# Four attention layers on one core: another order of work at the first layer's batch end, and another way to normalise the last quarter

**Profiler page.** One profiled execution on the slowest core, in us unless ns is written; L12 is line 12 of the kernel. 1 busy time (PEld: TensorE's weight loads), 2 busy tenths in 40 slices (PEclk: granted clock), 3 DMA queues, 4 the chain that ended last, 5 costly groups with the idle time before them and its releaser, 6 DMA issues. The chain is left out here.

```text
span 6101.6 us, 78523 instructions
## 1 busy us (share of the span) xinstructions
PE 5284.8 (87%) x25344; PEld 2701.7 (44%) x25344; DVE 3759.2 (62%) x5492; ACT 2492.9 (41%) x2964; POOL 2634.6 (43%) x1373
## 2 busy tenths in 40 slices
PE   6888888888888897899999999878869989999996
PEld 3454444444444444344444444367734444344442
DVE  5746464546454542776766776557757767776773
ACT  2534343443434342243434444445514444444443
POOL 1424242424243342365555655610014655555556
PEclk7989898898989898799989999989969999998998
DMA  4223131313131210233232332133332222323230
GB/s 124 70 60 83 51 81 45 88 39 87 42 85 56 71 43 28 74 95 80 63 91 76 88 92 63 55 118 121 101 93 55 84 79 74 88 57 91 64 88 29
DMA packets 337309, 453.43 MB, mean 74 GB/s; under 512 B 65282, under 2 KB 229506, under 8 KB 336898
## 3 DMA queue, kind: packets, MB, share of 16 engines
q1 hardware_dynamic: 336898, 448.04, 26.3%
HBM read 225.59 MB, written 68.68 MB: 48 GB/s over the span
## 5 line engine op out<-in xcount | busy, mean ns | idle before, releaser
L1321 POOL TENSOR_TENSOR L_probs<-L_probs,L_edge_t 128x1024 f32<-128x1024 f32 x768 | 1876.0, 2443 | 2226.3 <-ACT L_probs L906 2207.1
L1075 DVE TENSOR_REDUCE L_max_part<-L_small 128x1 f32<-128x512 f32 x2880 | 1866.9, 684 | 1220.3 <-PE L_small L618 1187.8
L618 PE MATMUL L_small<-L_k_stack,L_q_stack 96*128 96x512 f32 (+1 forms) x2880 | 1332.4, 515 | 158.8 <-DVE L_max_part L1075 108.1
L906 ACT ACTIVATE L_probs<-L_big 128x1024 f32<-128x1024 f32 x768 | 786.2, 1024 | 1522.5 <-PE L_big L649 1521.4
L1120 DVE TENSOR_TENSOR L_probs<-L_big,L_edge_t 128x1024 f32<-128x1024 f32 x768 | 936.7, 1220 | 417.3 <-ACT L_big L906 411.1
L649 PE MATMUL L_big<-L_q_stack,L_k_stack 98*128 98x512 f32 (+1 forms) x3072 | 1004.5, 440 | 140.7 <-DVE L_probs L1120 62.4
L618 PEld LDWEIGHTS L_small<-L_k_stack,L_q_stack 96*128 96x128 f32 (+1 forms) x2880 | 552.1, 201 | 996.0 <-DVE L_max_part L1075 579.5
L663 PE MATMUL L_pv<-L_probs,L_v 128*32 128x512 f32 x6144 | 895.7, 657 | 0.3
L669 PE MATMUL L_rowsum<-L_probs,ones 128*32 128x512 f32 x6144 | 852.4, 628 | 0.0
L906 ACT ACTIVATE L_big<-L_big 128x1024 f32<-128x1024 f32 x768 | 782.4, 1019 | 31.1 <-PE L_big L649 30.7
L649 PEld LDWEIGHTS L_big<-L_q_stack,L_k_stack 98*128 98x128 f32 (+1 forms) x3072 | 590.8, 205 | 450.8 <-DVE L_probs L1120 160.5
(11 more groups left out here) (126 smaller groups left out, 4630.1 us busy)
## 6 DMA issues: line engine op xcount, KB each, us to landing
L_edge_t<-adj_turned SPq DMA_DIRECT2D x256, 256.0 KB, 5.1
L_q_stack<-L_split_hi SPq DMA_DIRECT2D x384, 128.0 KB, 2.4
L_k_stack<-L_split_hi SPq DMA_DIRECT2D x384, 128.0 KB, 2.5
L_adj<-in_adj SPq DMA_DIRECT2D x128, 256.0 KB, 3.0
adj_turned<-L_edge_t SPq DMA_DIRECT2D x128, 256.0 KB, 2.1
L_adj<-in_adj SPq DMA_DIRECT2D x64, 512.0 KB, 3.6
L_q_stack<-L_split_lo SPq DMA_DIRECT2D x192, 128.0 KB, 2.4
L_k_stack<-L_split_lo SPq DMA_DIRECT2D x192, 128.0 KB, 2.5
```

The costliest lines, as they stand in the source:

```text
L618: pe.matmul(tile[:, :], qs[g][0:k_max, h, c * P:(c + 1) * P], ks[g][0:k_max, h, mh * HALF:(mh + 1) * HALF], start=True, stop=True).then_in ...
L906: act.activation(out, tile[:, :], ACT.Exp).then_inc(exp_done, 1)
L1075: dve.tensor_reduce(max_part[:, h * NC + c, mh:mh + 1], tile[:, :], AX.X, ALU.max).then_inc(max_taken, 1)
L1321: pool.tensor_tensor(pr, pr, et[:, mc, None, nh * HALF:(nh + 1) * HALF].to_broadcast([P, 2, HALF]), ALU.mult).then_inc(probs_ready[0], 1)
```

**Starting point.**

| | before |
|---|---|
| time, median of 3 (range) | 6099.32 us (6096.24 to 6103.44) |
| profiled execution: its time, its span | 6103.35 us, 6101.6 us |
| busy share of the span: TensorE (PE), VectorE (DVE), ScalarE (ACT), GpSimd (POOL) | 87%, 62%, 41%, 43% |
| granted TensorE clock, mean over the span | 0.899 of full speed |
| PE, batch end of L0 (594.7 to 717.4 us, the second batch): busy before and after the first feed-forward tile | 28.72 of 44.8 us, 69.98 of 77.9 us |
| granted clock in these two parts | 0.77, 0.96 |

**Task.**

```python
# L0, per graph: normed = layernorm(hidden); q, k, v = normed @ W + b, 8 heads of 32
logits = einsum('bhnd,bhmd->bhnm', q, k) / sqrt(32) + (2 * adj - 1)
weights = softmax(logits) * (0.25 + 0.75 * adj)
weights = weights / maximum(weights.sum(-1), 1e-6)
hidden = hidden + (weights @ v) @ Wo + bo
h2 = layernorm(hidden)
out = hidden + gelu(h2 @ Wf1 + bf1) @ Wf2 + bf2
# L1: attention with a bias of log(adj + 1e-9), + x;  L2: one attention head on a masked graph
# L3: attention with a bias of log(clip(adj)), @ Wo + bo, layernorm(x + out)
```

**Change tried.** In L0, but for the last batch, the value projections of the next batch move from the end of phase 1 to between the output projections of the two halves. All 64 maxima go with the feed-forward tiles: three behind each of the 16 halves of an `f1` tile, four behind each quarter of the first `f2` tile, none behind the second, in whose midst the maxima are turned. The last quarter of every L0 batch, and of the last batch of L1 and L3, is no longer copied, sent through DMAs and multiplied by GpSimd: DVE takes the reciprocal of the whole `rowsum` (128x512) from PSUM and multiplies `pv` by it from PSUM (`normalise_last`). ScalarE's and GpSimd's work follows the new order. `norm_no` numbers the quarters that still take the old way. Left out below: new semaphores, the argument `last` in calls, and the same renumbering in two more places.

```diff
...
+        def norm_no(b, q):
+            return b * (3 if is_l0 else 4) + q
...
-        CLOSE_L0 = ([("wo", 0)] + [("max", 14)] + [("wo", 1)] + [("max", 2)] + [("ln", 0)] + [("f1", 0)] * 4
-                    + [("ln", 1)] + [("f2", 0)] + [("f1", 1)] * 4 + [("f2", 1)])
-        assert sum(n if what == "max" else {"f1": 4, "f2": 2 * HC}.get(what, 0) for what, n in CLOSE_L0) == MAX_UNITS
-        CLOSE_TILES = [item for item in CLOSE_L0 if item[0] != "max"]
-        C_TILES = len(CLOSE_TILES) if is_l0 else 2
+        F1_MAXIMA, F2_MAXIMA = 3, (4, 0)
+        CLOSE_L0 = ([("wo", 0), ("v", 0), ("v", 1), ("wo", 1), ("ln", 0)] + [("f1", 0)] * 4
+                    + [("ln", 1), ("f2", 0)] + [("f1", 1)] * 4 + [("f2", 1)])
+        assert FC * 2 * F1_MAXIMA + HC * sum(F2_MAXIMA) == MAX_UNITS
+        C_TILES = sum(what != "v" for what, _ in CLOSE_L0) if is_l0 else 2
+
+        def close_items(last):
+
+            items, tiles = [], 0
+            for what, j in CLOSE_L0:
+                if not (last and what == "v"):
+                    items.append((what, j, tiles))
+                    tiles += what != "v"
+            return items
...
                     max_rows(b + 1, 0)
-                    norm_dma(b, 3, 0)
-                    stack(b + 1, 1, 1)
-                    for part in (1, 2, 3):
-                        norm_dma(b, 3, part)
-                    stack(b + 1, 1, 2)
-                    stack(b + 1, 1, 3)
-                elif last:
-                    for part in range(4):
-                        norm_dma(b, 3, part)
+                    for h in range(1, GH):
+                        stack(b + 1, 1, h)
...
                 if mc == 0:
-                    wait_from(pe, pv_copied, (b * 4 + g * 2 + s // NC) * 2)
+                    wait_from(pe, pv_copied, norm_no(b, g * 2 + s // NC) * 2)
+                if is_l0 and (g, s) == (0, 0):
+                    wait_from(pe, last_ot_ready, b)
...
                     if g == 0 and not (first or is_l0) and s in CLOSE_STEPS:
-                        close_half(b - 1, CLOSE_STEPS.index(s))
+                        close_half(b - 1, CLOSE_STEPS.index(s), False)
...
                 sum_probs(b, g, STEPS - 2)
-                if g == 1 and not last:
+                if g == 1 and not (last or is_l0):
                     project_v(b + 1, 0)
                 attend(b, g, STEPS - 1)
                 sum_probs(b, g, STEPS - 1)
-                if g == 1 and not last:
+                if g == 1 and not (last or is_l0):
                     project_v(b + 1, 1)
-            def close_half(b, j):
-                if j == 0:
-                    pe.wait_ge(ot_ready, (b + 1) * 4)
+            def close_half(b, j, last):
+                if j == 0 and not last:
+                    pe.wait_ge(ot_ready, norm_no(b + 1, 0))
+                if j == 0 and last:
+                    pe.wait_ge(ot_ready, norm_no(b, 3))
+                if j == 1 and last:
+                    pe.wait_ge(last_ot_ready, 1)
...
-                for what, j in CLOSE_L0:
-                    if what == "max":
-                        some_maxima(j)
-                        continue
-                    if what == "wo":
-                        pe.wait_ge(ot_ready, b * 4 + 3 + j)
+                for what, j, _ in close_items(last):
+                    if what == "v":
+                        project_v(b + 1, j)
+                    elif what == "wo":
+                        if j == 0:
+                            pe.wait_ge(ot_ready, norm_no(b, 3))
+                        else:
+                            pe.wait_ge(last_ot_ready, b + 1)
...
                                 mm.then_inc(c_made, 1)
-                            some_maxima(2)
+                            some_maxima(F1_MAXIMA)
...
                                 mm.then_inc(c_made, 1)
-                            some_maxima(2)
+                            some_maxima(F2_MAXIMA[j])
+                            if (j, c) == (1, 0) and not last:
+                                turn_max(b + 1, 1)
                     if what in ("wo", "ln"):
                         mm.then_inc(c_made, 1)
-                if not last:
-                    turn_max(b + 1, 1)
...
                 elif last:
-                    close_half(b, 0)
-                    close_half(b, 1)
+                    close_half(b, 0, True)
+                    close_half(b, 1, True)
...
             def copy_pv(b, q):
-                n = b * 4 + q
-                act.wait_ge(pv_done, (n + 1) * NC)
+                n = norm_no(b, q)
+                act.wait_ge(pv_done, (b * 4 + q + 1) * NC)
...
                     exp_edge(b + 1, 0, NC - 1)
-                if g == 1 and not last:
+                if g == 1 and not (last or is_l0):
                     copy_v(b + 1, 0)
-                copy_pv(b, 2 * g + 1)
-                if g == 1 and not last:
+                if g == 0 or not (is_l0 or last):
+                    copy_pv(b, 2 * g + 1)
+                if g == 1 and not (last or is_l0):
...
-            def close_l0(b):
+            def close_l0(b, last):
                 n_f1 = 0
-                for i, (what, j) in enumerate(CLOSE_TILES):
+                for what, j, i in close_items(last):
+                    if what == "v":
+                        copy_v(b + 1, j)
+                        if j == 1:
+                            y_norm(b, 0)
+                        continue
                     t = big_slot()
-                    if what == "wo":
-                        y_norm(b, j)
                     if what in ("wo", "f2"):
+                        if last and (what, j) == ("wo", 1):
+                            y_norm(b, 0)
...
                         op.then_inc(h2_ready, 1)
+                        if j == 0:
+                            y_norm(b, 1)
...
             def recip(b, q):
-                n = b * 4 + q
+                n = norm_no(b, q)
...
+            def normalise_last(b):
+
+                dve.wait_ge(pv_done, (b * 4 + 4) * NC)
+                dve.wait_ge(sums_out, norm_no(b, 3) * DMA)
+                dve.reciprocal(sums[:, :], rowsum[:, :]).then_inc(sums_inverted, 1)
+                dve.wait_ge(sums_inverted, b + 1 if is_l0 else 1)
+                dve.tensor_tensor(ot[:, 1, HALF:N], pv[:, :], sums[:, :], ALU.mult).then_inc(last_ot_ready, 1)
...
                 if g == 1 and not last:
-                    skip_big(2)
                     if is_l0:
                         edge_factor(b + 1, 0, NC - 1)
+                    else:
+                        skip_big(2)
...
-            def add_tile(b, j, i, ready):
+            def add_tile(b, j, i, tile, ready):
                 dve.wait_ge(c_made, b * C_TILES + i + 1)
                 flat_y = y[j][:, :, :].rearrange("p c d -> p (c d)")
-                dve.tensor_tensor(flat_y, flat_y, big[i % 2][:, :], ALU.add).then_inc(ready, 1)
+                dve.tensor_tensor(flat_y, flat_y, tile[:, :], ALU.add).then_inc(ready, 1)
             def close_l0(b, last):
-                u, i = 0, 0
+                u = 0
...
-                for what, j in CLOSE_L0:
-                    if what == "max":
-                        if i == 1:
-                            some_maxima(5)
-                            recip(b, 3)
-                            some_maxima(j - 5)
-                        else:
-                            some_maxima(j)
-                        continue
+                for what, j, i in close_items(last):
+                    tile = big_slot()
                     if what == "wo":
                         dve.wait_ge(c_biased, b * 2 + j + 1)
-                        add_tile(b, j, i, y_ready)
+                        add_tile(b, j, i, tile, y_ready)
                         y_stats(b, j)
                     elif what == "f1":
-                        some_maxima(4)
+                        some_maxima(2 * F1_MAXIMA)
                     elif what == "f2":
-                        some_maxima(2 * HC)
+                        some_maxima(HC * F2_MAXIMA[j])
+                        if j == 1 and not last:
+                            negate_max(b + 1, 1)
+                            max_to_rows(b + 1, 1)
                         dve.wait_ge(out_mid, b * 2 + j + 1)
-                        add_tile(b, j, i, out_ready)
-                    i += 1
-                if not last:
-                    negate_max(b + 1, 1)
-                    max_to_rows(b + 1, 1)
+                        add_tile(b, j, i, tile, out_ready)
...
                 if is_l0:
+                    normalise_last(b)
                     close_l0(b, last)
                 elif last:
-                    recip(b, 3)
+                    normalise_last(b)
...
                 phase(b, 1, first, last)
-                if not last:
+                if not (last or is_l0):
...
                     c_rstd(b, 0)
-                    normalise(b, 3)
+                    if not last:
```

(9 more changed lines are left out.)

**Forecast.** TensorE sets the pace at an L0 batch end, through waits, then its own work. Per batch 25.5 - 20.4 + 4.5, near 10 us, 65 to 70 for seven, plus about 40 at layer ends: 105, taken as 95; 6004 us, 8 in 10 between 5975 and 6055.

**After the run.** New time over old: 0.9775, so faster.

The changed kernel takes 5963.26 us (median of 4 runs, 5957.85 to 5968.95), the kernel before 6101.38 us (median of 4, 6096.24 to 6104.14). The ratio is 0.9775, 95% interval 0.976 to 0.979: faster by 2.2%, about 138 us. The profiled execution took 5968.08 us, its span is 5966.3 us and its mean granted clock 0.915.

What follows compares the result with a forecast made beforehand.

Steps and rivals of the forecast that it cites:

- sum of 105: Whole kernel: 65 to 70 us saved over seven L0 batches plus about 40 at the last batches of L0, L1, L3.
- first stretch: L0 batch end, first value projection to first feed-forward tile: 44.8 us before, about 19 after, 25 to 26 less.
- wide reciprocal: DVE's 512-wide reciprocal in the last quarter's normalisation: estimated at about 3.2 us from widths 1 and 16.
- price in the feed-forward tiles: L0 feed-forward tiles per batch: maxima add 15 us in f1 halves, 8 in first f2 tile, second f2 tile -2.6.
- layer ends: Last batch of L0, L1 and L3: each loses most of a 14 us wait and some slow matmuls, about 40 us.
- term for the end of the batch: L0 batch end, per batch: the 2.5 us wait for the maxima and about 2 us of slow or idle starts go.
- wait for the maxima: TensorE at the L0 batch end, after the feed-forward tiles: 2.5 us of waiting per batch goes.
- about 2 of slow or idle starts: L0 batch, TensorE: about 2 us of slow or idle starts per batch go, beside the wait for the maxima.
- 73.2 us of feed-forward tiles: L0 batch end before the change: feed-forward tiles and maxima take 73.2 us, with 2.5 us of waiting named after them.
- for waits not seen: Whole kernel: allowance that lowered the expected saving from 105 to 95 us.

**Why the forecast had the direction right and the size too small.**

The forecast said 6004 us, 95 less than before, from a sum of 105; measured are 138 less, 12 us below its range.

**The main cause of the gain is the normalisation from PSUM together with what it makes room for.** Put back the old way of normalising (copies, four DMAs, a product on GpSimd) with all the rest as changed, and the kernel takes 6091.93 us, a ratio of 0.9987 to the kernel before: TensorE then waits 11.17 us between value and second output projection. With DVE's reciprocal (3.36 us) and product (0.69) the normalised quarter is ready half a us behind the first output projection (592.50 and 591.99 us in the second batch), long before the value projections end. So the 16 maxima of the first stretch, most of which had filled the old wait, could leave, and the stretch from the end of attention to the first feed-forward tile went from 44.8 to 18.3 us. No run has the new normalisation with all the rest as before, so what it gives without the new places is not shown.

**The first stretch was sized rightly.** The forecast put it at about 19 us; it is 18.3. So the stretch lost 26.5 us where the sum had 25.5, 7 us more over seven batches. The wide reciprocal was extended in a line from widths 1 and 16 to 3.2 us; it takes 3.36.

**The price in the feed-forward tiles was sized rightly.** The forecast put half an f1 tile with three maxima at 3.1 us and a quarter of the first f2 tile with four at 5.9; they take 3.24 and 5.57 (637.20 - 631.63), and the third maximum in a row waits for DVE (0.56 us), as it said. From the first feed-forward tile to the next batch its terms add 15.9 us (20.4 - 4.5). At the entry of the loop over batches and at its exit the trace has 15.5 and 15.0 more (88.9 and 88.9 instead of 73.4 and 73.9). At the five back edges, where one pass of the loop follows another, it has 10.7 to 11.6 more.

**The layer ends were sized rightly.** The forecast gave about 40 us to the last batches of L0, L1 and L3; the last of L0 gave 11.9 and what follows L0 29. The 29 is uncertain by some 10 us, for so much do profiles with the same code there differ.

**The step that failed is the term for the end of the batch.** It allowed, beside the wait for the maxima, "about 2 of slow or idle starts" and no more. The rows that it counted end with the turned maxima (and its 73.2 us of feed-forward tiles hold the 2.5 us of waiting already, which it named beside them); the way from there to the next first score it did not name. In the kernel before, TensorE stood idle there for 4.2 to 4.5 us at each of the five back edges, marked "issue" in the profile. The change ended that, five times 4.2 us or 21 in all. With the sum of 105 this makes 126 of the 135 us between the two profiles.

What filled this time is the loop's branch in TensorE's sequencer: 4.1 to 4.4 us at the back edges before, begun right behind the turned maxima, for which TensorE had waited 2.48 us with nothing left to run. In the changed kernel it takes 3.3 to 3.8 us and begins while 19 matmuls are still to run, which just cover it. The rows to see this in lay in the trace of before: the gap stood at the back edges and not at the loop's entry and exit, and the branch has rows of its own.

Three runs show that the place of the wait decides. Changing only the end of the batch in the kernel before (the turn amid the second f2 tile, that tile's eight maxima in the first stretch) took the gap away and gave 6051.96 us (ratio 0.9926). Putting the wait for the maxima back at the end of the changed kernel brought the gap back, 4.69 us idle in the second batch, at 5991.36 us. Leaving the turn last, but with its wait long met, kept the gap away, at 5952.35 us. So the loop's branch is hidden when TensorE has enough matmuls to run that wait for nothing, and it is laid bare when the body ends in an unmet wait.

**The second slip was taking 10 us off the sum** "for waits not seen". No row stood behind that allowance, and the waits that appeared (1.54 us before the first f1 tile, 0.56 at every third maximum) lay within the terms of the sum.

**The place of the value projections counts by the clock too.** Moved back to the end of the phase in the changed kernel, they leave a 3.67 us wait for the layer norm, and the kernel takes 6019.77 us. That is some 54 us of the gain, where the waits alone gave an estimate of 36: the f1 matmuls behind the wait ran at half speed for about 10 us. In the changed kernel the granted clock of the whole batch end is 1.00, where the first stretch had 0.77.

What stays open: how long L1 to L3 take differs by some 10 to 14 us between profiles of kernels with the same code there, and the kernel with the met wait was faster than the changed one by 11 us, at the edge of what the runs resolve.

**What to carry to other kernels.**

An idle gap marked "issue" at a loop's back edge is not a fixed price: look at the sequencer's branch there and at what the engine waited for before it, and put work that waits for nothing behind the last wait of the body (here the branch needed about 4 us of it). Before filler work is moved out of a wait, see what ends the wait, and shorten that first; here all the moves were worth 0.13% with the old normalisation in place, although the hidden loop branch was among them. When a wait goes, count the matmuls behind it at the clock that the rows show with and without it.

**What the runs showed of the hardware.**

- A taken loop branch on TensorE is long: 4.07 to 4.44 us at the five back edges of L0 in the kernel before, 0.08 us at the exit, where it is not taken. The Trainium skill, "Advanced Engine Details and Errata", section "Control Flow Timing", gives about 108 ns for a compare-and-branch. The trace does not agree for a back edge: 4.30 us in the second batch of the kernel before, and the measurement decides. Why it takes so long no run here shows.
- Where that branch is bare, TensorE stands idle for 4.1 to 4.7 us; where matmuls are left to run, for 0.1 us at most in the changed kernel. The same page, section "Sequencer Loop", says that the sequencer pushes engine instructions into a queue and reads on. The trace agrees: in the changed kernel the branch begins at 690.1 us with 19 matmuls still to run, 3.9 us ahead of the next first score, and with the turn last and its wait met it begins at 687.6, ahead of the turn at 691.19. In no run does it begin with more than 19 left.
- The clock falls to half behind waits: after 3.67 us idle a transposition took 1.97 us instead of 1.04, and after another 1.54 us idle four f1 matmuls took 3.78 us, then 3.62, then 1.88 again, the levels of 1.2 and 2.4 GHz. The Trainium skill, "TensorE: Matmul & The Clock Gate", section "What's actually happening", has the clock gated by how busy the array has lately been, with these two levels. The trace agrees: 0.77 granted in the first stretch before, with waits of 4.78 and 7.35 us, and 1.00 in that of the changed kernel, where the only wait is 1.54 us.
- A reciprocal on DVE grows with its width: 0.153 us for 1 element in a row, 0.243 for 16, 3.358 for 512 from PSUM.
